# A four-layer decoder: the two cross attentions with heads of 8, one over the softmax sums by ScalarE with a Newton step, and small copies moved between engines

## The chip, the cores and the metric

The kernel runs on one core of one Trainium2 chip. The metric is the device time of one execution in microseconds (us); lower is better. The engines of the core are TensorE (PE in the profile), VectorE (DVE), ScalarE (ACT), GpSimd (POOL) and SyncE (SP).

## The reference

A pre-norm decoder of four layers works on x of 16 sequences x 256 tokens x 128 features and a context of 16 x 64 x 128. Each layer adds a self attention, a cross attention and a feed-forward block. Only two of the twelve blocks are touched, L0_xattn and L2_xattn, both with 16 heads of 8:

```python
# L0_xattn: queries from x, keys and values from the context
q = lora_linear(x, Wq, bq, Aq, Bq)          # 16 heads of 8
k, v = split(lora_linear(feature, Wf, bf, Af, Bf))
att = where(tril(ones(256, 64)), q k^T / sqrt(8), -inf)
y = softmax(att) v;  out = lora_linear(y, Wp, bp, Ap, Bp)

# L2_xattn: the same without mask or biases, q and k times a table, and a router
rw = x . router_w;  top_w, top_idx = top_k(rw, 64)
att = softmax((q * f(pos)) (k * f(pos))^T / sqrt(8)) v
out[top_idx] = (att out_w) * top_w          # 0 for the other tokens
```

All is float32. The kernel computes L2_xattn for all 256 tokens and multiplies each with its router score, or with 0 when 64 or more tokens of the sequence rank above it.

## The kernel before, in words

Both blocks are built by `cross_attention_small` with the helper class `Cross`. The program of each engine is written out by hand. A loop over `phases` is a software pipeline: in one phase the norm belongs to sequence n+3, the projection of queries (`ph.tokens`) to n+2, the search for the row maxima (`ph.rows`) to n+1, scores, exponentials and values (`ph.quads`) to n, and the division and output projection (`ph.late`) to n-1. One phase therefore does one sequence of 256 queries, and each block has 16 sequences. There is no planner: the order of the calls in each engine's loop is the order of its queue. Engines meet through semaphores.

Matmul results that are read once go through two alternating PSUM banks, `m.work[0]` and `m.work[1]`. `Order.open` (L90) gives the next bank to TensorE and makes it wait until the bank's reader has released it; `Order.wait` makes the reader wait for the result. In a phase of L0_xattn TensorE opens eight: xT, rows 0, q, rows 1, rows 2, out, rows 3, mT. In L2_xattn there is a ninth, `router`, after q, so there the banks swap roles from phase to phase.

What happens in one phase, for the sequence parts named above:

- `pe_unit`/`dve_unit` (L1537, L1554): four times, TensorE multiplies queries with the key slots `Ks` (32 rows per head group, 4 copies of the keys, each masked to one head) and VectorE reduces the maximum over the keys (TENSOR_REDUCE, L1559). Units 0 and 2 use the head groups 0 and 1, that is rows 0 to 63 of the array, units 1 and 3 rows 64 to 127.
- `dve_pair`, `pe_max`, `dve_max` (L1562 to L1585): VectorE writes the negated maxima as two bf16 parts, TensorE transposes them (L1579), VectorE copies the transposed block into `mT` (L1585).
- `pe_turn_tokens`, `act_turn_tokens` (L254, L262): TensorE transposes the normalised tokens, ScalarE copies them into `xT`. `pe_query` (L1518) waits for that copy. ScalarE (L0, L1522) or VectorE (L2, L1527) takes the queries.
- `dve_slots` (L1534): VectorE writes the key slots with one multiplication of 128x256.
- `pe_scores`, `act_probs` (L1598, L1607, L1616): in two steps TensorE adds the maxima and the scores in `st_bank`, ScalarE takes the exponential of 128x1024. The second step waits for the first exponential, since there is one `st_bank`. Step 0 uses head groups 0 and 1, step 1 groups 2 and 3.
- `pe_values`, `dve_values`, `pe_out`, `dve_out`: products with V and with ones (the sums) go to `o_banks`; VectorE takes the reciprocal of the sums (L1645) and multiplies (L1646); TensorE projects (L1653); VectorE adds to X.
- In L2 `route` (L1721) makes 128 equal rows of the router scores, ScalarE copies them to `rows` (L1783). `own_scores` (L1823, L1825) picks for each token its own score: a product with the identity of 128x256 and a reduction. `ranks` (L1830 to L1839) counts how many tokens lie above. VectorE's order is: late division, unit 0, query, slots, unit 1, norm statistics, own scores, unit 2, normalise, ranks, output, unit 3, pair, mT copy.
- The norm's root is made by GpSimd (L243, L244) between the statistics and `normalise` (L1817).

`link` is a semaphore wait for the instruction just issued on the same engine.

## Time and profile before

| | us |
|---|---|
| median of 3 runs | 5868.64 |
| lowest and highest run | 5863.0, 5894.31 |
| profiled execution, its time | 5880.57 |
| profiled execution, its span | 5878.8 |
| L0_xattn, steady loop of phases | 559.5 to 713.0 of the span |
| L2_xattn, steady loop of phases | 4064.5 to 4283.0 of the span |

The span runs from the first to the last instruction of the profiled execution. 1.8 us of that execution's time lie outside its span. Mean granted TensorE clock of the span: 0.937 of full speed. Rows of a timeline have the start from the beginning of the span, then the duration.

### The profile page before, as it was taken

The page shows a single profiled execution, that of the slowest core. Times are in us where ns is not written, and L with a number is a line of the kernel's source. Part 1 is how long each engine was busy: PE and PEld are TensorE (multiplying, and loading weights), DVE is VectorE, ACT ScalarE, POOL GpSimd, SP SyncE. Part 2 cuts the span into 40 slices and gives each one's busy share as a digit, 9 for nine tenths or more (in the row PEclk, how much of TensorE's full clock was granted, in tenths as well). Part 3 has the DMA queues.
Part 4 walks back from the last instruction along what each step waited for, and adds up shares of the span by engine and source line. Part 5 has one row for each costly group of instructions (what it writes and reads, how often), then busy time and mean ns, then how long its engine had stood idle before and what let it go on. Part 6 is the DMA issues. An engine that isn't in the chain of part 4 may idle for free. (4 is left out here: it accounts for less than half of the span.)

```text
span 5878.8 us, 73229 instructions
## 1 busy us (share of the span) xinstructions
PE 5267.8 (90%) x28002; PEld 2835.2 (48%) x28002; DVE 3004.5 (51%) x6282; ACT 2224.0 (38%) x3896; POOL 1000.2 (17%) x1428
## 2 busy tenths in 40 slices
PE   6998799997998899999979978887889967998999
PEld 2454444443554455555543345554434346885443
DVE  4664633334775555555535546665755433445442
ACT  2332254442443444444434335551133212434443
POOL 1221100001222233333330024441000000000000
PEclk9998999997998999999989989997689968999999
DMA  2000000000000000000000000000000000000000
GB/s 76 1 1 1 1 0 1 0 1 17 1 1 1 1 1 1 1 1 1 1 17 1 1 35 1 1 1 1 1 1 1 18 29 1 1 1 1 1 1 15
DMA packets 9879, 34.57 MB, mean 6 GB/s; under 512 B 1196, under 2 KB 6828, under 8 KB 8516
## 3 DMA queue, kind: packets, MB, share of 16 engines
q1 hardware_dynamic: 8784, 28.17, 1.3%
q8 instruction: 223, 3.65, 0.3%
q10 hardware_dynamic: 756, 1.80, 0.1%
q14 instruction: 116, 0.95, 0.1%
HBM read 27.87 MB, written 2.10 MB: 5 GB/s over the span
## 5 line engine op out<-in xcount | busy, mean ns | idle before, releaser
L2887 PE MATMUL expert_sum<-hidden,L_ffn_weights 128*128 128x512 f32 (+1 forms) x1600 | 839.3, 612 | 1.5 <-DVE hidden L3055 1.4
L3055 DVE TENSOR_TENSOR hidden<-hidden,weight_wide 128x512 f32<-128x512 f32 (+1 forms) x736 | 501.3, 690 | 627.8 <-ACT hidden L2970 582.6
L2970 ACT ACTIVATE hidden<-hidden_up,L_ffn_weights 128x512 f32<-128x512 f32 x576 | 395.3, 687 | 590.6 <-PE hidden_up L2868 590.5
L2868 PE MATMUL hidden_up<-tokens_T,L_ffn_weights 128*128 128x512 f32 x1152 | 587.6, 598 | 0.9 <-ACT hidden L2970 0.9
L2887 PEld LDWEIGHTS expert_sum<-hidden,L_ffn_weights 128*128 128x128 f32 (+1 forms) x1600 | 280.8, 190 | 309.4 <-issue 282.6
L2868 PEld LDWEIGHTS hidden_up<-tokens_T,L_ffn_weights 128*128 128x128 f32 x1152 | 220.6, 193 | 274.6 <-issue 248.2
L2073 ACT ACTIVATE probs_T<-scores_T 128x1024 f32<-128x1024 f32 (+1 forms) x256 | 236.0, 922 | 279.4 <-PE scores_T L2061 278.4
L786 ACT ACTIVATE probs_T<-scores_T 128x1536 f32<-128x1536 f32 x128 | 185.7, 1451 | 396.1 <-PE scores_T L768 396.1
L3043 DVE TENSOR_TENSOR hidden<-hidden_up,gate 128x512 f32<-128x512 f32 (+1 forms) x224 | 154.5, 690 | 315.3 <-ACT gate L2965 314.7
L718 DVE TENSOR_REDUCE negmax<-work 128x4 f32<-128x1024 f32 (+1 forms) x192 | 233.2, 1218 | 137.2 <-PE work L709 137.0
L2113 PE MATMUL values<-probs_T,V 128*64 128x256 f32 (+1 forms) x2048 | 251.5, 366 | 50.6 <-ACT attn_out_T L2142 48.9
L2965 ACT ACTIVATE gate<-hidden_up 128x512 f32<-128x512 f32 (+1 forms) x224 | 133.5, 597 | 411.4 <-PE hidden_up L2865 407.1
L2095 POOL TENSOR_TENSOR probs_added<-probs_T 128x512 f32<-128x512 f32 x128 | 168.8, 1318 | 681.7 <-ACT probs_T L2073 644.1
L768 PE MATMUL scores_T<-Q_slots,QK_T 32*128 32x512 f32 x768 | 278.1, 620 | 0.0
L2012 DVE TENSOR_REDUCE negmax<-work 128x2 f32<-128x640 f32 x256 | 199.0, 819 | 127.7 <-PE work L1983 127.7
L705 PE MATMUL work<-K_slots,QK_T 32*128 32x512 f32 x768 | 256.9, 666 | 7.3 <-DVE negmax L718 7.3
L2061 PE MATMUL scores_T<-QT,KT 64*128 64x256 f32 (+1 forms) x2048 | 251.1, 364 | 12.9 <-ACT probs_T L2073 8.8
L2864 PE MATMUL hidden_up<-tokens_T,L_ffn_weights 128*128 128x512 f32 (+1 forms) x448 | 233.2, 602 | 6.5 <-DVE hidden L3043 6.4
L2865 PE MATMUL hidden_up<-tokens_T,L_ffn_weights 128*128 128x512 f32 (+1 forms) x448 | 231.3, 598 | 0.0
L2061 PEld LDWEIGHTS scores_T<-QT,KT 64*128 64x128 f32 x2048 | 187.9, 188 | 75.4 <-issue 40.5
L2459 DVE TENSOR_REDUCE square_sums<-squares 128x16 f32<-128x1024 f32 (+2 forms) x144 | 144.4, 1003 | 147.8 <-ACT squares L2402 147.8
L243 POOL TENSOR_SCALAR rstd<-mean_var 128x2 f32<-128x2 f32 (+1 forms) x136 | 31.4, 231 | 1103.7 <-DVE mean_var L228 796.1
(444 smaller groups left out, 9517.5 us busy)
## 6 DMA issues: line engine op xcount, KB each, us to landing
L_ffn_weights<-L_ffn_weights_dram SPq DMA_DIRECT2D x1, 5244.0 KB, 17.3
L_ffn_weights<-L_ffn_weights_dram SPq DMA_DIRECT2D x1, 4184.0 KB, 17.6
L_ffn_weights<-L_ffn_weights_dram SPq DMA_DIRECT2D x1, 3108.0 KB, 14.5
L_ffn_weights<-L_ffn_weights_dram SPq DMA_DIRECT2D x1, 2276.0 KB, 8.3
L_xattn_weights<-L_xattn_weights_dram SPq DMA_DIRECT2D x1, 2124.0 KB, 8.2
L_xattn_weights<-L_xattn_weights_dram SPq DMA_DIRECT2D x1, 2115.0 KB, 7.7
out_dram<-X SPq DMA_DIRECT2D x1, 2048.0 KB, 8.7
L_attn_weights<-L_attn_weights_dram SPq DMA_DIRECT2D x1, 1184.5 KB, 5.3
```

The source lines that it names most:

```text
L705: nc.tensor.matmul(bank[:, a * 512:(a + 1) * 512], self.QK[g, bi, 0, t * P:(t + 1) * P], self.Ks[g, j0:j0 + nj, 0:nk], start=True, stop=False)
L718: nc.vector.tensor_reduce(own, bank[:, :].rearrange("p (a j k) -> p a j k", a=2, k=nk), AX.X, ALU.max).then_inc(order.free(("rows", fi, u) ...
L768: return nc.tensor.matmul(m.st_bank[:, bank, :], self.QK[self.group(g), bi, 1, q0:q0 + P], self.Qs[self.group(g), bi, j:j + nj, q0:S], sta ...
L2061: last = nc.tensor.matmul(m.st_bank[:, a, c:c + nq], self.kt(bi, p, a, k0, P), self.QT[self.half(a), bi, p, q0:q0 + nq], start=not self.ct ...
L2073: nc.scalar.activation(self.PT[:, n % 3, :, 0:cols], m.st_bank[:, :, 0:cols], ACT.Exp, scale=self.scale).then_inc(m.sem.exp_done, 1)
L2113: last = nc.tensor.matmul(m.o_bank[self.half(a), q0:q0 + nq], self.V[:, bi, x, h * self.HD:(h + 1) * self.HD], self.PT[:, n % 3, a, c:c + ...
L2864: nc.tensor.matmul(m.up_banks[2 * (j % 2)][0:x.rows, :], x.gate, mine, start=True, stop=True)
L2865: nc.tensor.matmul(m.up_banks[2 * (j % 2) + 1][0:x.rows, :], x.up, mine, start=True, stop=True).then_inc(sem.hidden_full, 1)
L2868: nc.tensor.matmul(m.up_banks[j % 4][0:x.rows, :], x.up, mine, start=True, stop=True).then_inc(sem.hidden_full, 1)
L2887: nc.tensor.matmul(m.y_banks[g % 2][:, :], x.down, hidden[0:x.rows, j % RING, :], start=c == 0 and down_bias is None, stop=c == N - 1).the ...
L2970: nc.scalar.activation(hidden[0:x.rows, j % RING, :], m.up_banks[j % 4][0:x.rows, :], x.act, bias=0.0 if x.bias is None else x.bias).then_ ...
L3055: nc.vector.tensor_tensor(own, own, wide[0:x.rows, n % 3, :], ALU.mult).then_inc(sem.scaled, 1)
```

## The change

Four things move in both blocks or in L2_xattn. (1) One over the sums: ScalarE computes exp(-ln(sum)) in two linked instructions at the start of its phase, VectorE refines it with a Newton step and multiplies: three linked instructions in place of the reciprocal and the product. VectorE does this after unit 0 in place of before it. A table set with both functions is preloaded when the block begins. (2) The key slots are written by ScalarE in four instructions of 128x64 per sequence, after the first exponential (and, in L2, the copy of the router rows). (3) The copy of the transposed maxima goes from VectorE to ScalarE, as the last of ScalarE's phase. (4) In L2 TensorE turns the first row of `rows` into columns with two one-row transposes, and VectorE copies 128x2 of them, in place of the product with the identity and the reduction. This opens a tenth work bank, `own`, between rows 1 and rows 2.

```diff
@@ Cross.__init__
+        self.log = sb("log_sum", [P, S], F32)
+        self.fix = sb("sum_correction", [P, S], F32)
+        m.nc.scalar.preload_act_table_set("natural_log_exp_and_others")
-    def dve_slots(self, dve, order, ph):
+    def act_slots(self, act, order, ph):
...
+        for j in range(4):
+            last = m.nc.scalar.activation(self.Ks[:, n, j, :], self.kT[:, n * SC:(n + 1) * SC], ACT.Identity,
+                                          scale=m.slots[:, j:j + 1])
+        last.then_inc(m.sem.heads_ready, 1)
@@ dve_pair
+        if ph.rows.n:
+            order.copied(dve, ("mT", ph.rows.n - 1))
-    def dve_max(self, dve, order, ph):
+    def act_max(self, act, order, ph):
...
+        self.m.nc.scalar.copy(self.mT[:, ph.rows.bi, :], bank[:, 0:S]).then_inc(order.free(name), 1)
@@ dve_values
-        dve.wait_ge(m.sem.pv_done, self.STEPS * (ph.late.n + 1))
+        dve.wait_ge(m.sem.r_ready, ph.late.n + 1)
-        link(nc.vector.reciprocal(self.R[:, :], o[:, S:2 * S]))
-        nc.vector.tensor_tensor(self.On[:, :], o[:, 0:S], self.R[:, :], ALU.mult).then_inc(m.sem.o_free, 1)
+        link(nc.vector.tensor_tensor(self.fix[:, :], o[:, S:2 * S], self.R[:, :], ALU.mult))
+        link(nc.vector.scalar_tensor_tensor(self.fix[:, :], self.fix[:, :], -2.0, self.R[:, :], ALU.add, ALU.mult))
+        nc.vector.scalar_tensor_tensor(self.On[:, :], o[:, 0:S], -1.0, self.fix[:, :], ALU.mult, ALU.mult
+                                       ).then_inc(m.sem.o_free, 1)
+    def act_values(self, act, link, ph):
+        act.wait_ge(m.sem.pv_done, self.STEPS * (ph.late.n + 1))
+        if ph.late.n:
+            act.wait_ge(m.sem.o_free, ph.late.n)
+        link(nc.scalar.activation(self.log[:, :], m.o_banks[ph.late.bi][:, S:2 * S], ACT.Ln))
+        nc.scalar.activation(self.R[:, :], self.log[:, :], ACT.Exp, scale=-1.0).then_inc(m.sem.r_ready, 1)
@@ TensorE's loop, between pe_scores(ph, 1) and pe_unit(ph, 2)
+                        if ph.tokens and router:
+                            order.copied(pe, ("router", ph.tokens.n))
+                            bank = order.open(pe, ("own", ph.tokens.n))
+                            for t in range(QT):
+                                last = nc.tensor.transpose(bank[:, t:t + 1], rows[0:1, t * P:(t + 1) * P], m.ident[0:1, 0:1])
+                            last.then_inc(sem.work_full, 1)
@@ ScalarE's loop
                     for ph in phases:
+                        if ph.late:
+                            heads.act_values(act, link, ph)
                         if ph.tokens:
                             act_turn_tokens(m, act, order, ("xT", ph.tokens.n), QT)
...
+                        if ph.tokens:
+                            heads.act_slots(act, order, ph)
                         if ph.quads:
                             heads.act_probs(act, ph, 1)
+                        if ph.rows:
+                            heads.act_max(act, order, ph)
@@ VectorE: own_scores, and its loop
                     def own_scores(ph):
+                        bank = order.wait(dve, ("own", ph.tokens.n))
+                        nc.vector.tensor_copy(score[:, ph.tokens.n * QT:(ph.tokens.n + 1) * QT], bank[:, 0:QT]
+                                              ).then_inc(order.free(("own", ph.tokens.n)), 1)
+                        order.copied(dve, ("own", ph.tokens.n))
                         order.copied(dve, ("router", ph.tokens.n))
-                        link(nc.vector.tensor_tensor(own[:, :, :], rows[:, :].rearrange("p (t q) -> p t q", q=P),
-                                                     m.ident[:, :].unsqueeze(1).broadcast_to([P, QT, P]), ALU.mult))
-                        link(nc.vector.tensor_reduce(score[:, ph.tokens.n * QT:(ph.tokens.n + 1) * QT], own[:, :, :], AX.X, ALU.add))
...
+                        if ph.rows:
+                            heads.dve_unit(dve, order, ph, 0)
                         if ph.late:
                             heads.dve_values(dve, link, ph)
-                        if ph.rows:
-                            heads.dve_unit(dve, order, ph, 0)
...
-                        if ph.tokens:
-                            heads.dve_slots(dve, order, ph)
...
-                            heads.dve_max(dve, order, ph)
```

## Rows read from the trace of the kernel before

**Rows 1.** The page, part 1: busy time of each engine.
```profile
PE 5267.8 (90%) x28002; PEld 2835.2 (48%) x28002; DVE 3004.5 (51%) x6282; ACT 2224.0 (38%) x3896; POOL 1000.2 (17%) x1428
```
**Rows 2.** Windows (start:end, length, busy time per engine, PEclk): both loops, three single phases.
```profile
559.50:713.00 153.50, 130.65 (x1278) 67.62 (x1280) 106.25 (x255) 40.80 (x55) 19.90 (x36) 1.00 0.01 1
4064.50:4283.00 218.50, 191.12 (x1228) 100.09 (x1228) 154.71 (x388) 40.18 (x56) 12.14 (x24) 0.66 0.00 1
...
542.91:558.58 15.67, 15.04 (x86) 6.39 (x87) 5.22 (x16) 2.91 (x4) 1.66 (x3) 0.50 0.00 0
...
4079.31:4092.21 12.90, 8.79 (x84) 4.84 (x85) 11.30 (x29) 2.70 (x4) 1.01 (x2) 1.00 0.01 1
4108.19:4124.27 16.08, 13.93 (x84) 7.27 (x85) 11.31 (x29) 2.81 (x4) 1.01 (x2) 0.64 0.00 0
```
**Rows 3.** Timeline of L0_xattn, the start of one phase.
```profile
569.49 0.28 PE L1579 MATMUL work<-identb,negmax_pair 128*128 128x128 bf16 x2 [0.66 <-DVE negmax_pair L1570]
...
569.81 0.29 DVE L1585 COPY negmax_T<-work 128x256 bf16<-128x256 bf16 x1 [0.38 <-PE work L1579]
570.02 1.75 DVE L1645 RECIPROCAL one_over_sum<-values 128x256 f32<-128x256 f32 x1
570.04 0.38 ACT L262 ACTIVATE xT<-work 128x256 f32<-128x256 f32 x1 [3.40 <-PE work L254]
...
571.11 0.60 PE L1518 MATMUL work<-xT,L_xattn_weights 128*128 128x256 f32 x2
```
**Rows 4.** Timeline of L2_xattn, middle of a phase at half clock.
```profile
4116.03 0.69 DVE L1559 TENSOR_REDUCE negmax<-work 128x8 f32<-128x512 f32 x1 [3.74 <-PE work L1547]
...
4116.21 0.80 PE L1547 MATMUL work<-K_slots,QT 32*128 32x256 f32 x2
...
4117.06 1.06 PE L1607 MATMUL scores_T<-QT,K_slots 32*128 32x256 f32 x4
...
4117.31 0.39 DVE L1823 TENSOR_TENSOR router_own<-router_rows,ident 128x256 f32<-128x256 f32 x1
...
4117.87 0.71 POOL L244 TENSOR_TENSOR rstd<-rstd,minus_half 128x2 f32<-128x2 f32 x1
...
4118.29 0.69 DVE L1559 TENSOR_REDUCE negmax<-work 128x8 f32<-128x512 f32 x1
...
4118.90 0.59 DVE L1817 TENSOR_SCALAR xn<-X,mean_var,rstd 128x128 f32<-128x128 f32 x2
```
**Rows 5.** Timeline of L2_xattn, a phase at full clock.
```profile
4079.31 0.28 PE L1579 MATMUL work<-identb,negmax_pair 128*128 128x128 bf16 x2 [1.86 <-DVE negmax_pair L1570]
...
4080.70 0.70 PE L1518 MATMUL work<-xT,L_xattn_weights 128*128 128x256 f32 x2
...
4084.07 0.69 DVE L1559 TENSOR_REDUCE negmax<-work 128x8 f32<-128x512 f32 x1 [0.77 <-PE work L1547]
```
**Rows 6.** VectorE's groups in L2_xattn by shape (busy us, mean ns | idle before).
```profile
L1834 DVE SCALAR_TENSOR_TENSOR more<-router_rows,router_score,same 128x256 f32<-128x256 f32 x32 | 14.1, 482 | 0.6
...
L1646 DVE TENSOR_TENSOR attn_out_T<-values,one_over_sum 128x256 f32<-128x256 f32 x16 | 6.8, 424 | 0.5
...
L1839 DVE SCALAR_TENSOR_TENSOR router_score<-rank,router_score 128x2 f32<-128x2 f32 x16 | 2.6, 160 | 0.6
```
**Rows 7.** ScalarE's groups from 4020 to 4320 us by shape.
```profile
L262 ACT ACTIVATE xT<-work 128x256 f32<-128x256 f32 x16 | 6.1, 384 | 88.9 <-PE work L254 88.9
...
L2941 ACT COPY logits<-work 128x64 f32<-128x64 f32 x1 | 0.2, 213 | 3.7 <-PE work L2830 3.7
```
**Rows 8.** Timeline of ScalarE in L1_attn: a linked logarithm and exponential.
```profile
1442.03 0.23 ACT L1008 ACTIVATE ms_log<-ms 128x40 f32<-128x40 f32 x1
1442.29 0.24 ACT L1009 ACTIVATE inverse_roots<-ms_log 128x40 f32<-128x40 f32 x1
1442.43 0.91 ACT L1026 COPY V<-qkv 128x32 f32<-128x32 f32 x7
```
**Rows 9.** The line that preloads the table set in L1_attn.
```profile
L914 ACT ACT_TABLE_LOAD  x1: 1283/1283/1283, 1387.6 to 1387.6; - x1
```

More of the change, by code:

```diff
@@ L1528, in dve_query @@
                                        ).then_inc(order.free(("q", ph.tokens.n)), 1)
-    def dve_slots(self, dve, order, ph):
-        m, n, shape = self.m, ph.tokens.n, [P, 4, SC]
+    def act_slots(self, act, order, ph):
+        m, n = self.m, ph.tokens.n
         if n == 0:
-            order.copied(dve, "k")
-        m.nc.vector.tensor_tensor(self.Ks[:, n, :, :], self.kT[:, n * SC:(n + 1) * SC].unsqueeze(1).broadcast_to(shape),
-                                  m.slots[:, :].unsqueeze(2).broadcast_to(shape), ALU.mult).then_inc(m.sem.heads_ready, 1)
+            order.copied(act, "k")
+        for j in range(4):
+            last = m.nc.scalar.activation(self.Ks[:, n, j, :], self.kT[:, n * SC:(n + 1) * SC], ACT.Identity,
+                                          scale=m.slots[:, j:j + 1])
+        last.then_inc(m.sem.heads_ready, 1)
     def pe_unit(self, pe, order, ph, u):
@@ L1580, in pe_max @@
         last.then_inc(m.sem.work_full, 1)
-    def dve_max(self, dve, order, ph):
+    def act_max(self, act, order, ph):
         name = ("mT", ph.rows.n)
-        bank = order.wait(dve, name).bitcast(BF16)
-        self.m.nc.vector.tensor_copy(self.mT[:, ph.rows.bi, :], bank[:, 0:S]).then_inc(order.free(name), 1)
+        bank = order.wait(act, name).bitcast(BF16)
+        self.m.nc.scalar.copy(self.mT[:, ph.rows.bi, :], bank[:, 0:S]).then_inc(order.free(name), 1)
     def pe_scores(self, pe, order, ph, s):
@@ L1642, in dve_values @@
         m, nc = self.m, self.m.nc
-        dve.wait_ge(m.sem.pv_done, self.STEPS * (ph.late.n + 1))
+        dve.wait_ge(m.sem.r_ready, ph.late.n + 1)
         o = m.o_banks[ph.late.bi]
-        link(nc.vector.reciprocal(self.R[:, :], o[:, S:2 * S]))
-        nc.vector.tensor_tensor(self.On[:, :], o[:, 0:S], self.R[:, :], ALU.mult).then_inc(m.sem.o_free, 1)
+        link(nc.vector.tensor_tensor(self.fix[:, :], o[:, S:2 * S], self.R[:, :], ALU.mult))
[3 more added lines that the diff above has]
+    def act_values(self, act, link, ph):
+        m, nc = self.m, self.m.nc
+        act.wait_ge(m.sem.pv_done, self.STEPS * (ph.late.n + 1))
[3 more added lines that the diff above has]
+        nc.scalar.activation(self.R[:, :], self.log[:, :], ACT.Exp, scale=-1.0).then_inc(m.sem.r_ready, 1)
     def pe_out(self, pe, order, ph, w):
@@ L1688, in cross_attention_small @@
             rows = sb("router_rows", [P, S], F32)
-            own = sb("router_own", [P, QT, P], F32)
             score = sb("router_score", [P, B * QT], F32)
@@ L1769, in _ @@
                 def _(act):
+                    link = Chain(act, sem.act_step)
                     held.wait(act)
```

## The prediction
> **What bounds the kernel now.** The page's part 1 says that TensorE is busy for 90% of the span and VectorE for 51% [rows 1], but that is a mean over twelve blocks, and the change is in two of them. So the next view is the windows of their steady loops [rows 2]. L0_xattn takes 153.5 us between 559.5 and 713.0, all at full clock. Its phases repeat every 10.76 us. L2_xattn takes 218.5 us for 15 phases, 14.57 each, at a mean granted clock of 0.66 of full speed. A phase there takes 12.90 us when the clock stays at its upper level (2.4 GHz) and 16.08 when it is mostly at the lower (1.2 GHz).
>
> Then the timelines, to see which wait ends last. I count from T, the start of the transposes of the maxima (L1579), the point where a phase closes.
>
> In L0 TensorE sets the period. The trace shows it idle for 0.66 us before T, for VectorE's pair [rows 3], and otherwise in order through its list. VectorE's reciprocal of 1.75 us follows T at once and its end releases nothing that TensorE is waiting for: the query product (L1518) starts at T + 1.62 (571.11 - 569.49), after unit 0, while the tokens' copy by ScalarE runs from T + 0.55 (570.04).
>
> In L2 the period is TensorE's stretch from T to the end of unit 1, and then VectorE's unbroken chain from the reduction of unit 1 to the pair. In the phase of T = 4108.19 [rows 2] the first is 7.84 us (the reduction starts at 4116.03 [rows 4]) and the second 8.24. At full clock the first is 4.76 (4084.07 - 4079.31 [rows 5]), and there TensorE stood for 1.86 us before T, waiting for the pair [rows 5]. So in L2 VectorE's work behind unit 1 is worth its full length, and work ahead of unit 1 only if TensorE waits for it. The reciprocal and the key slots lie ahead of unit 1.
>
> **The change part by part.** *One over the sums.* VectorE loses 1.75 + 0.42 and gains a product of 0.42 and two three-operand instructions of 0.48 each [rows 3, 6], 1.4 us with two link gaps of some 0.03. It saves 0.8 us per phase, but on work that lies before unit 1. In L0 this is worth nothing. Reducing unit 0 earlier lets TensorE start unit 1 earlier, but its second score step waits for the first exponential anyway.
>
> ScalarE gains two linked instructions right behind T, and the copy into `xT`, for which the query product waits, now stands behind them and behind the copy of the maxima. This is the new price. The maxima reach the copying engine at T + 0.32 (569.81 [rows 3]). A 128x256 ScalarE instruction takes 0.38 [rows 7]. An instruction that doesn't wait starts some 0.09 before the end of the one ahead (1442.29 + 0.24 against 1442.43), and a linked one 0.03 after it (1442.03 + 0.23 against 1442.29) [rows 8]. The logarithm of 128x256 isn't in the trace. From below it costs 0.38 as the copy, from above 0.42 (0.23 for 40 columns [rows 8] plus 216 columns at 0.89 ns, the slope between the 64 and the 256 columns of rows 7, (384 - 213)/192). I take 0.40 for it and for the exponential. So: maxima copied from T + 0.32, ln from T + 0.60 to 1.00, exp from 1.03 to 1.43, `xT` from 1.34 to 1.72, query product from T + 1.79 (0.06 for the semaphore).
>
> *Maxima copied by ScalarE.* 0.38 in place of 0.29 [rows 3, 7]: unit 0 waits for that bank, so it and the query behind it can't start before they did plus 0.08.
>
> Together: in L0 the query moves from T + 1.62 to 1.79, +0.17 in the 12 phases of that pattern (T from 569.5 to 687.9), and +0.08 in 4 more: +2.4 us. In L2 the query stood at T + 1.39 in 7 phases that were at full clock there (4080.70 - 4079.31 [rows 5]), and at about T + 2.0 in the others, where unit 0 at half clock covers all but the 0.08. The 7 lose up to 0.40. At full clock 0.1 of it comes back, since TensorE there also waited for VectorE before the router product and unit 1, and VectorE is now earlier. 7 x 0.33 + 9 x 0.08 = +3.0 us.
>
> *Key slots by ScalarE.* VectorE loses one instruction ahead of unit 1, worth nothing. ScalarE gains four of 128x64. From below one costs 0.21, as the copy of that size, from above 0.38, as one of 256 columns [rows 7], so 0.8 to 1.5 us in all; I take 1.0. They run between the two exponentials and are needed a phase later. ScalarE is busy for 40.8 of 153.5 us in L0's loop [rows 2], so it idles for 7.9 us of each phase there, and more in L2: that is the cover. Should the second exponential's scores come before they are done, it would be late by what is left, at most 1.5 us. In the first phase of each block they stand before unit 0 of the first sequence with about a microsecond to spare. 0.
>
> *Own scores by TensorE.* VectorE loses 0.98 us (4117.31 to 4118.29 [rows 4]) from the chain that counts and gains a copy of two columns, 0.16 [rows 6] and a wait for itself of 0.04. But of these 0.78 us only part arrives. The reduction of unit 2 then ends early, and `normalise` has to wait for GpSimd's root, which ends at 4117.87 + 0.71 = 4118.58, 0.32 before `normalise` starts today (4118.90 [rows 4]). With a semaphore of 0.05 the gain is at most 0.27. Unit 2 must also wait for the bank that the reduction of unit 1 frees (the tenth bank makes them share one), so it starts at about 4116.8 in place of 4116.21 and ends near 4118.0. The reduction of unit 2 would then end at 4118.7, a gain of 0.24. At full clock I work out 0.17 in the same way. 15 phases x 0.22 = -3.3 us. The two transposes themselves are some 0.3 to 0.6 us of TensorE in a stretch where it later waits 1.86 [rows 5]: covered.
>
> *Ends.* In the last phase of each block nothing overlaps: 1.75 + 0.42 becomes ln, exp and 1.4 us, +0.15 each, +0.3. *Preloading:* one load of 1.28 us per block [rows 9] while ScalarE waits for the first products: 0.
>
> Here the Trainium skill warns. "ScalarE: Activation LUTs", section "What ACT_TABLE_LOAD costs", has 1.28 us for a load and some 2.66 for a switch of sets with its drain, and "Table sets: the hidden batching unit" says that one set has both functions. The load agrees with 1283 ns in rows 9, and the stage of rows 8 agrees with the shared set.
>
> Sum: +2.4 (L0) + 3.0 - 3.3 (L2) + 0.3 = +2.4 us. On the profiled execution's 5880.57 that is 5883.0. Its time lies 11.9 above the median of the runs shown, so for the median I say 5868.64 + 2.4 = 5871.
>
> **The rivals.** *Own transposes stuck behind the scores (slower, small).* If they don't pass the second score step, they start after 4118.12 (4117.06 + 1.06 [rows 4]), need about 0.5, and unit 2, which shares their rows of the array, ends some 1.2 later, at 4119.85. Its reduction starts 1.6 us later than today's 4118.29. In the 13 phases that are at half clock at that place: +21, and the 3.3 saved is lost: 5895. Against it: unit 2, issued behind the whole score step, starts at 4116.21 while that step's last products start at 4117.06 or later [rows 4]. 
>
> *L2 at full clock (faster).* The clock there switches between its levels, and the change shifts the idle time before T. With all 15 phases like the one of 12.90, plus 0.30 and minus 0.17, they take 13.03 in place of 14.57: -23, so 5848. For it: L0 holds full clock at nearly the same work. Against it: in the 12.90 phase TensorE still idles 1.86 us before T [rows 5], and the new wait for `xT` lies right behind it.
>
> *L2 at half clock throughout:* 16.08 + 0.08 - 0.24 = 15.92 in place of 14.57: +20, 5891.
>
> *L0 loses full clock (slower; the other side).* TensorE's idle time in a phase grows by 0.25 on the 1.60 that it has ((153.5 - 130.65) us over 14.27 phases [rows 2]). A phase at half clock took 15.67 [rows 2], 4.9 more. Break-even with no other effect is the first phase lost; 6 phases are past 0.5%, all 12 are +59: 5901 to 5930. Against it: the clock held through 153 us, and 0.25 is little.
>
> *Tables alternate (the change doesn't do what it says).* Two loads in each of 30 phases, 2.57 us each on the way to `xT`: +77 and more, 5948. Against it: L1_attn runs such a pair in each of its 16 phases (one stands in rows 8), and the line that preloads its set has one load in all [rows 9].
>
> **How the numbers follow.** Forecast 0.50 (its own range 5862 to 5882), own transposes stuck 0.12, L2 at full clock 0.13, L2 at half clock 0.09, L0 loses the clock 0.12, tables 0.03, rest 0.01. What a measurement can tell from no change is about 0.5%, 29 us. The full-clock case reaches 29 us only with luck in the runs, of which one stood at 5894 and two at 5863 and 5869; I give faster 0.10. Slower takes most of the L0 case, the tables and a little of the two around +20: 0.15. Same: 0.75. The range runs from beyond the full-clock case to half of the L0 case: 5842 to 5910.
>
> **What would show it.** In L0: a period of 10.9 to 11.0, `xT` copied from T + 1.34, the query product at T + 1.79. In L2: `normalise` waits for GpSimd's root, the period at full clock is about 13.0, and the own transposes start with the second score step. No reciprocal, and one table load per block. I am wrong if PEclk in either loop differs by over 0.1 from rows 2, if the query product isn't bound by `xT`, or if VectorE's chain behind unit 1 shrinks by over 0.3 us.

## The result, and the profile after

The changed kernel takes 5909.2 us (median of 11 runs, 5900.8 to 5918.9) against 5885.5 for the kernel before on the same chip (11 runs, 5862.3 to 5908.3): the ratio is 1.0047, with a 95% interval of 1.0033 to 1.0062. It is slower, by 19 to 36 us, where I had forecast +2.4. The profiled execution took 5903.31 us with a span of 5901.6. A second measurement, late in the study, gave 1.0037 [1.0021, 1.0053].

The page's part 1 of the changed kernel, which answers to [rows 1]: VectorE lost 54 us of work, ScalarE gained 63, TensorE gained 20 without new work worth that much. A TensorE that is busier with the same products is one at a lower clock: the mean granted clock of the span is 0.934 of full speed, where it was 0.937.

```profile
PE 5288.0 (90%) x28034; PEld 2840.3 (48%) x28034; DVE 2950.1 (50%) x6234; ACT 2287.4 (39%) x4122; POOL 996.9 (17%) x1428
```

Windows of the changed kernel, with the columns of [rows 2]: L0's loop; L2's loop; two phases of L0; one phase of L2 at full clock and one at half clock.

```profile
559.50:713.00 153.50, 130.16 (x1230) 64.99 (x1230) 82.94 (x235) 64.43 (x144) 19.84 (x36) 0.97 0.00 1
4082.60:4286.00 203.40, 177.24 (x1118) 92.78 (x1118) 119.85 (x345) 61.30 (x143) 11.15 (x24) 0.66 0.00 1
579.60:594.78 15.18, 13.57 (x91) 6.36 (x91) 6.21 (x18) 4.88 (x11) 1.65 (x3) 0.66 0.01 2
594.78:605.82 11.04, 9.28 (x90) 4.64 (x90) 6.21 (x18) 4.82 (x11) 1.65 (x3) 1.00 0.00 0
4257.61:4270.57 12.96, 9.10 (x86) 5.05 (x86) 9.29 (x27) 4.61 (x11) 0.93 (x2) 1.00 0.01 2
4113.69:4129.97 16.28, 13.96 (x87) 7.28 (x87) 9.32 (x27) 4.73 (x11) 0.93 (x2) 0.64 0.01 2
```

A phase of L0 takes 11.05 in place of 10.76. One of them, the phase of 579.60, is at half clock for part of its length (PEclk 0.66) and takes 15.18. In L2 a full-clock phase takes 12.96 (before 12.90) and a half-clock phase 16.28 (before 16.08).

The timeline of L0 in the changed kernel, start of the phase of T = 594.78 (T is the start of L1586, L1579 before). It answers to [rows 3]. ScalarE now has four instructions in a row, and `xT` is the last: it starts at T + 1.33, where it stood at T + 0.55. The query product (L1521) follows it at T + 1.84, before at T + 1.62, and TensorE waited for `xT`.

```profile
594.78 0.29 PE L1586 MATMUL work<-identb,negmax_pair 128*128 128x128 bf16 x2 [0.65 <-DVE negmax_pair L1577]
...
595.10 0.37 ACT L1592 COPY negmax_T<-work 128x256 bf16<-128x256 bf16 x1 [4.61 <-PE work L1586]
595.37 0.39 ACT L1663 ACTIVATE log_sum<-values 128x256 f32<-128x256 f32 x1
...
595.79 0.42 ACT L1664 ACTIVATE one_over_sum<-log_sum 128x256 f32<-128x256 f32 x1
596.11 0.36 ACT L262 ACTIVATE xT<-work 128x256 f32<-128x256 f32 x1
596.59 0.30 PEld L1521 LDWEIGHTS work<-xT,L_xattn_weights 128*128 128x128 f32 x2 [0.23 <-ACT xT L262]
596.62 0.67 PE L1521 MATMUL work<-xT,L_xattn_weights 128*128 128x256 f32 x2
```

The timeline of L2 in the changed kernel, middle of a half-clock phase, which answers to [rows 4]. TensorE does the two transposes of the router's own scores (L1760) at 4121.80, together with the second score step. But VectorE's copy of them (L1853) waits 0.81 and starts at 4123.79, just after the last products of that score step end (4123.06 + 0.64 = 4123.70).

```profile
4121.61 0.69 DVE L1564 TENSOR_REDUCE negmax<-work 128x8 f32<-128x512 f32 x1 [3.44 <-PE work L1552]
...
4121.80 0.37 PE L1760 MATMUL work<-ident,router_rows 1*128 1x1 f32 x2
...
4123.06 0.64 PE L1614 MATMUL scores_T<-QT,K_slots 32*128 32x256 f32 x2
...
4123.79 0.16 DVE L1853 COPY router_score<-work 128x2 f32<-128x2 f32 x1 [0.81 <-PE work L1552]
4123.98 0.69 DVE L1564 TENSOR_REDUCE negmax<-work 128x8 f32<-128x512 f32 x1
...
4124.59 0.59 DVE L1847 TENSOR_SCALAR xn<-X,mean_var,rstd 128x128 f32<-128x128 f32 x2
```

ScalarE's and VectorE's groups between 4020 and 4320 us in the changed kernel, by shape. They answer to [rows 6, 7]: busy us, mean ns, then idle time before. One table load stands in this block.

```profile
L1538 ACT ACTIVATE K_slots<-kT,slots 128x64 f32<-128x64 f32 x64 | 17.0, 339 | 0.0
L1664 ACT ACTIVATE one_over_sum<-log_sum 128x256 f32<-128x256 f32 x16 | 6.7, 416 | 0.5
L1663 ACT ACTIVATE log_sum<-values 128x256 f32<-128x256 f32 x16 | 6.2, 390 | 3.9 <-PE values L1641 3.9
L1592 ACT COPY negmax_T<-work 128x256 bf16<-128x256 bf16 x16 | 6.0, 372 | 88.9 <-PE work L1586 88.9
...
L1456 ACT ACT_TABLE_LOAD x1 | 1.3, 1283 | 18.7 <-PEq L128 18.7
```
```profile
L1653 DVE SCALAR_TENSOR_TENSOR sum_correction<-sum_correction,one_over_sum 128x256 f32<-128x256 f32 x16 | 6.8, 425 | 0.5
...
L1853 DVE COPY router_score<-work 128x2 f32<-128x2 f32 x16 | 2.5, 156 | 11.3 <-PE work L1552 11.2
```

Where the 22.8 us of span went, counted from the first to the last product or activation of each block: L0_xattn 200.7 to 208.9 (+8.2), L2_xattn 266.2 to 270.0 (+3.8). L0_ffn, which the change doesn't touch, 627.2 to 630.0 (+2.8), and L1_attn, untouched too, 472.9 to 483.4 (+10.5). That makes 25.3. L1_xattn, untouched as well, was 1.4 shorter (1176.2 to 1174.8), the load at the start 0.7 and L0_attn 0.4. All other blocks and the gaps between them agree within 0.4.

### The profile page after: what moved, and what is told of

Read it like the earlier page. It is cut to its first block and busy times, and to the rows that moved or that the text cites. A ratio compares the mean times of both kernels' runs of the same rounds, so it can differ in the third digit from the quotient of the medians.

```text
span 5901.6 us, 73518 instructions
## 1 busy us (share of the span) xinstructions
PE 5288.0 (90%) x28034; PEld 2840.3 (48%) x28034; DVE 2950.1 (50%) x6234; ACT 2287.4 (39%) x4122; POOL 996.9 (17%) x1428
```

## The experiments

For each run stand below its median, the ratio to the kernel before with its 95% interval in brackets and, from its trace, the length of a steady phase. My theory after the result: ScalarE's queue holds up `xT`, and everything in L0 follows from that; and in L2 the own transposes don't give what I expected, since their end is told too late. The rival: the key slots or the new table set cost something, or the whole difference is a matter of where the clock happens to stand.

### ScalarE's queue in front of `xT`

The first run issues the logarithm and exponential a half phase earlier, at the end of the phase before.

```diff
-                        if ph.late:
-                            heads.act_values(act, link, ph)        # start of the phase
...
+                            heads.act_values(act, link, ph.quads)  # end of the phase before
```

> The changed kernel, with the logarithm and exponential of the sums issued ahead of the copy of the maxima in ScalarE's queue (end of the phase) in place of behind it. Theory A (queue order: the copy of the maxima holds back ln and exp, and they hold back the token copy): the token copy starts again near T + 0.6, the L0 query product at T + 1.70, the L0 period falls from 11.05 to 10.84 (only the 0.08 of the slower copy is left), L0_xattn takes 201 to 203 us in place of 208.9; the whole about 5 us under the changed kernel, more if no phase of L0 loses the clock. Rival B (the clock: less busy VectorE or TensorE loses full clock whatever the order): the period at full clock still falls, but phases at half clock stay as frequent, L0 near 206 to 209. Rival C (ScalarE's added work as such): nothing moves.

5890.9 us (12 runs), ratio to the kernel before 1.0007 [0.9991, 1.0023]. L0_xattn takes 202.3 and its phase 10.83. Timeline of this run in L0: `xT` is back at T + 0.59 and the query at T + 1.70.

```profile
569.20 0.42 ACT L1664 ACTIVATE one_over_sum<-log_sum 128x256 f32<-128x256 f32 x1
...
569.36 0.29 PE L1586 MATMUL work<-identb,negmax_pair 128*128 128x128 bf16 x2 [0.64 <-DVE negmax_pair L1577]
...
569.68 0.37 ACT L1592 COPY negmax_T<-work 128x256 bf16<-128x256 bf16 x1
569.95 0.39 ACT L262 ACTIVATE xT<-work 128x256 f32<-128x256 f32 x1
```

In L2 at half clock the logarithm and exponential come so late that they run just ahead of the maxima's copy and delay that (16.40 per phase), at full clock they don't (12.62). I had expected 5 us less than the changed kernel; the median came out 18 lower. The traces place it: L0_xattn is 6.6 and L2_xattn 9.9 us shorter than in the changed kernel, which is all of the 16.5 us between the two spans. So the order of one queue alone carries the phase of L0 from 11.05 to 10.83.

The second takes the other half of the queue away: the maxima are copied by VectorE again, the rest is the changed kernel.

```diff
-        bank = order.wait(act, name).bitcast(BF16)
-        self.m.nc.scalar.copy(self.mT[:, ph.rows.bi, :], ...)
+        bank = order.wait(dve, name).bitcast(BF16)
+        self.m.nc.vector.tensor_copy(self.mT[:, ph.rows.bi, :], ...)
```

> The changed kernel with the copy of the maxima back on VectorE. Theory A: ln and exp need no maxima and start as soon as the values are done, before T, so they end before the tokens are turned; the token copy is back at T + 0.55, unit 0 isn't held by 0.08, L0 period 10.76 as before the change, L0_xattn 200 to 202 us, L2 period at full clock 12.7 to 12.8. So two edits that are harmless alone cost together. Rival (ln and exp cost by themselves on the path): token copy at T + 1.0 or later, L0 period 10.95 or more.

5877.9 us (12 runs), 0.9988 [0.9973, 1.0004]. L0_xattn 200.9, phase 10.75; L2_xattn 263.0, full-clock phase 12.53, where I had expected 12.7 to 12.8. The timeline of this run in L2 shows what the prediction had not seen: the logarithm needs no place behind T. It starts by itself when the sums are there, three microseconds before T, while ScalarE has nothing to do. `xT` follows T by 0.86, as it does before at half clock. `normalise` (L1845) waits for GpSimd's root, as forecast.

```profile
4125.67 0.60 DVE L1845 TENSOR_SCALAR xn<-X,mean_var,rstd 128x128 f32<-128x128 f32 x2 [0.29 <-POOL rstd L244]
...
4127.89 0.38 ACT L1663 ACTIVATE log_sum<-values 128x256 f32<-128x256 f32 x1 [2.64 <-PE values L1641]
...
4128.30 0.42 ACT L1664 ACTIVATE one_over_sum<-log_sum 128x256 f32<-128x256 f32 x1
...
4131.04 0.39 PE L1586 MATMUL work<-identb,negmax_pair 128*128 128x128 bf16 x2 [3.22 <-DVE negmax_pair L1577]
...
4131.47 0.29 DVE L1592 COPY negmax_T<-work 128x256 bf16<-128x256 bf16 x1 [0.49 <-PE work L1586]
...
4131.90 0.38 ACT L262 ACTIVATE xT<-work 128x256 f32<-128x256 f32 x1 [3.18 <-PE work L254]
```

In the changed kernel the maxima's copy stands ahead of the logarithm in ScalarE's program. That copy waits for T, so the logarithm, ready long before, waits behind it.

Then each of the two parts alone on the kernel before. Part 1, one over the sums (its working, short):

```diff
-        link(nc.vector.reciprocal(self.R[:, :], o[:, S:2 * S]))
-        nc.vector.tensor_tensor(self.On[:, :], o[:, 0:S], self.R[:, :], ALU.mult)
+        link(nc.vector.tensor_tensor(self.fix[:, :], o[:, S:2 * S], self.R[:, :], ALU.mult))
+        link(nc.vector.scalar_tensor_tensor(self.fix[:, :], self.fix[:, :], -2.0, self.R[:, :], ALU.add, ALU.mult))
+        nc.vector.scalar_tensor_tensor(self.On[:, :], o[:, 0:S], -1.0, self.fix[:, :], ALU.mult, ALU.mult)
...
+        link(nc.scalar.activation(self.log[:, :], m.o_banks[ph.late.bi][:, S:2 * S], ACT.Ln))
+        nc.scalar.activation(self.R[:, :], self.log[:, :], ACT.Exp, scale=-1.0)
```

> The kernel before with part 1 alone: ln and exp on ScalarE, the Newton step on VectorE behind unit 0. Theory A (part 1 is harmless without the copy of the maxima ahead of it): ln starts before T, token copy at T + 0.55, L0 period 10.76, L0_xattn 200 to 202 us, L2 period at full clock 12.6 to 12.9 and at half clock 16.08 to 16.1; the whole within 0.2% of before, median 5870 to 5890. Rival (ln and exp are what costs): the L0 period is 10.95 or more, the median 5895 or more.

5869.1 us (10 runs), 0.9965 [0.9948, 0.9981]: the phase of L0 is 10.75, that of L2 at full clock 12.73. A repeat:

> Part 1 alone, once more: the direct gain in its blocks was 3 us (all in L2), the median 19 us below before. If the rest goes with the kernel: L1_attn at 467 again and the median 15 to 20 us below before; if by chance: a median 0 to 10 us below before.

5878.6 (12 runs), 0.9991 [0.9976, 1.0006]. Both stand at or below the kernel before. Part 3 alone, the maxima by ScalarE:

```diff
-        bank = order.wait(dve, name).bitcast(BF16)
-        self.m.nc.vector.tensor_copy(...)
+        bank = order.wait(act, name).bitcast(BF16)
+        self.m.nc.scalar.copy(...)
```

> The kernel before with part 3 alone: the copy of the maxima by ScalarE. Theory A (alone it costs only its own 0.08 us): L0 period 10.84, token copy at T + 0.59, L2 full clock 12.98, half clock 16.16; L0_xattn about 202 us; the whole +2 to +4 us, median 5880 to 5893. With part 1 alone at no cost, the 31 us between the changed kernel and the one with the copy back on VectorE would be an interaction and not a sum. Rival (part 3 alone carries the loss): L0 period 11.0, median 5900 or more.

5893.4 (12 runs), 1.0011 [0.9992, 1.0029]. L0 10.83, L2 12.80 at full and 16.16 at half clock. I had expected 12.98 at full clock: a miss on the better side. So in L0 one part costs nothing (10.75), the other 0.07 per phase, and both together 0.29. The price is the order of the two in one queue: with the logarithm first it is 10.83 again, as with the copy alone.

### The own scores

Own scores by VectorE again (its product with `ident` and the sum), the rest as changed:

```diff
-                            for t in range(QT):
-                                last = nc.tensor.transpose(bank[:, t:t + 1], rows[0:1, t * P:(t + 1) * P], m.ident[0:1, 0:1])
...
+                        link(nc.vector.tensor_tensor(own[:, :, :], rows..., m.ident..., ALU.mult))
+                        link(nc.vector.tensor_reduce(score[...], own[:, :, :], AX.X, ALU.add))
```

> The changed kernel with the own scores by VectorE as before (product with the identity and reduction, no own transposes, nine work banks). Theory A (the tiny transposes are executed at once but their semaphore is only raised when the score step ahead of them has ended, so VectorE waits and the 0.78 us saved are lost): VectorE's chain from the reduction of unit 1 to T goes from 8.36 back to 8.24 at half clock, the L2 period at half clock from 16.27 to 16.16, L2_xattn at most 2 us shorter, L0 unchanged. Rival (the own transposes are worth what VectorE saves): the L2 period grows by 0.5 to 0.8, L2_xattn by 8 to 12 us.

5900.4 (12 runs), 1.0028 [1.0014, 1.0042]. L2_xattn takes 270.0, which is within the 267.2 to 270.0 of the changed kernel's three traces; a phase takes 13.14 at full clock (changed 12.96) and 16.16 at half clock (changed 16.27). So the own scores save 0.18 in a phase at full clock and cost 0.11 in one at half clock, and a block that is mostly at half clock gains nothing.

The own transposes in front of the second score step, where nothing queued before them can hold back their end:

```diff
-                        if ph.quads:
-                            heads.pe_scores(pe, order, ph, 1)
                         if ph.tokens and router:      # own transposes
...
+                        if ph.quads:
+                            heads.pe_scores(pe, order, ph, 1)
```

> The changed kernel with the own transposes ahead of the second score step in TensorE's queue. Theory A (semaphores come in program order): VectorE finds the scores ready, no wait of 0.8 us before the two-column copy; the chain from unit 1 to T shrinks by 0.2 to 0.4 us at half clock (the root by GpSimd and unit 2 are next), L2_xattn 3 to 6 us shorter than in the changed kernel. At full clock TensorE may wait 0.1 us longer for the router rows. Rival (the wait is for unit 2's bank or for the transposes' own execution): VectorE waits as before and L2 stays at 270.

5899.3 (12 runs), 1.0015 [1.0000, 1.0031]; L2_xattn 269.6, half-clock phase 16.19. The copy no longer waits, but the reduction of unit 2 that follows it now waits 0.88 for its unit, and starts 2.29 after the reduction of unit 1, as it did before (2.26). I had expected 3 to 6 us: a miss. Unit 2, which is queued behind the same products, comes too late for VectorE to gain by the earlier copy.

Both mends together (maxima by VectorE, own transposes ahead of the score step):

```diff
-        bank = order.wait(act, name).bitcast(BF16)
+        bank = order.wait(dve, name).bitcast(BF16)
...
-                        if ph.quads:
-                            heads.pe_scores(pe, order, ph, 1)
                         if ph.tokens and router:      # own transposes
...
+                        if ph.quads:
+                            heads.pe_scores(pe, order, ph, 1)
```

> The changed kernel with both repairs: copy of the maxima by VectorE, own transposes ahead of the second score step. Theory A: L0 period 10.75, L2 at half clock 16.11 (16.19 less the 0.08 that moving the transposes gave), at full clock 12.5; L2_xattn 261 to 264 us; median 5868 to 5882. Rival (the repairs hinder each other, since TensorE waits for the router rows at the earlier place): half clock 16.3 or more, median 5885 or more.

5876.6 (12 runs), 0.9977 [0.9959, 0.9996]. The phases are as expected (16.11, 12.53); the block, 266.3 where I expected 261 to 264, is not. Its 14 steady phases took 212.6 us together, 212.1 in the run with only the maxima mended and in the kernel before; most of the rest lies in the closing phase (11.41 against 9.93) and behind it.

### What is late in L2: the ranks

With both mends TensorE still stands 3.22 us before T in L2 at full clock (T = 4212.50 of the last run), waiting for VectorE's pair. Behind the reduction of unit 1 VectorE spends 2.7 us on the ranks of the tokens. In the kernel before, the phase of [rows 5], they run from 4087.36 to 4090.06:

```profile
4087.36 0.87 DVE L1830 SCALAR_TENSOR_TENSOR same<-router_rows,router_score,L_xattn_weights 128x256 f32<-128x256 f32 x2
4088.26 0.88 DVE L1834 SCALAR_TENSOR_TENSOR more<-router_rows,router_score,same 128x256 f32<-128x256 f32 x2
4089.18 0.69 DVE L1838 TENSOR_REDUCE rank<-more 128x2 f32<-128x512 f32 x1
4089.90 0.16 DVE L1839 SCALAR_TENSOR_TENSOR router_score<-rank,router_score 128x2 f32<-128x2 f32 x1
```

On top of both mends I moved them to the start of the next phase, where VectorE waits for unit 0 and unit 1: the comparison before the reduction of unit 0, the rest behind the query.

```diff
+                        past = phases[i - 1] if router and phases[i - 1].tokens else None
+                        if past:
+                            compare(past)
...
+                        if past:
+                            choose(past)
...
-                        if ph.tokens and router:
-                            ranks(ph)
```

> As the last, and the ranks of L2 move from VectorE's chain behind unit 1 to the start of the next phase, where VectorE waits for TensorE (comparisons ahead of unit 0, choice behind the query). Theory A (in L2 only VectorE's work behind unit 1 is on the path): the chain loses 2.7 us; at full clock the period falls to about 11 to 11.5 us, at half clock TensorE becomes the bound at 15.2 to 15.7; TensorE idles less, so full clock is held more often; L2_xattn 225 to 250 us in place of 263, median 5840 to 5865. Rival (VectorE's total work bounds L2): the period stays at 12.5 and 16.1, median as the last kernel's.

5828.9 (6 runs, 5819 to 5852), 0.9887 [0.9865, 0.9909]. That is below the 5840 to 5865 that I expected. L2_xattn takes 208.3 in place of 266.2. Of 14 steady phases 11 take 10.68, at full clock; two take 12.77 and the first 14.60. In the timeline of this run TensorE waits 0.64 before T, as in L0, and VectorE does the comparisons (L1859, L1863) beside unit 0:

```profile
4119.78 0.28 PE L1586 MATMUL work<-identb,negmax_pair 128*128 128x128 bf16 x2 [0.64 <-DVE negmax_pair L1577]
...
4120.31 0.87 DVE L1859 SCALAR_TENSOR_TENSOR same<-router_rows,router_score,L_xattn_weights 128x256 f32<-128x256 f32 x2
...
4121.21 0.88 DVE L1863 SCALAR_TENSOR_TENSOR more<-router_rows,router_score,same 128x256 f32<-128x256 f32 x2
...
4122.01 0.68 DVE L1564 TENSOR_REDUCE negmax<-work 128x8 f32<-128x512 f32 x1
...
4125.11 0.68 DVE L1564 TENSOR_REDUCE negmax<-work 128x8 f32<-128x512 f32 x1
...
4127.67 0.60 DVE L1845 TENSOR_SCALAR xn<-X,mean_var,rstd 128x128 f32<-128x128 f32 x2 [0.29 <-POOL rstd L244]
```

The same move on the kernel before, without any part of the change (the edit above, with its reciprocal behind the ranks):

> The kernel before with one edit in L2: the ranks move to the start of the next phase, and there the late division goes behind the choice. Nothing of the change is in it. Theory A (VectorE's chain behind unit 1 is the path of L2, and full clock follows when TensorE stops idling ahead of T): L2 period 11 to 11.6 at full clock (2.4 us of work behind unit 1 gone, but the reciprocal of 1.75 now delays unit 1's reduction), full clock in most phases, L2_xattn 212 to 225 us in place of 266, median 5835 to 5850. Rival (the change's lighter VectorE is needed for it): L2_xattn over 240 us.

5864.0 (12 runs), 0.9959 [0.9942, 0.9976]; L2_xattn 239.8. Full-clock phases take 11.93, but about every second one fell to half clock (15.4). I had expected 5835 to 5850 and 212 to 225 for the block; 239.8 is what the rival said, that the lighter VectorE is needed for more. With part 1 added, but nothing else of the change:

```diff
-        link(nc.vector.reciprocal(self.R[:, :], o[:, S:2 * S]))
+        link(nc.scalar.activation(self.log[:, :], m.o_banks[ph.late.bi][:, S:2 * S], ACT.Ln))
+        nc.scalar.activation(self.R[:, :], self.log[:, :], ACT.Exp, scale=-1.0)
...
+                            compare(past)
...
+                            choose(past)
```

> Part 1 alone with the ranks moved to the start of the next phase. With nothing of the change the moved ranks gave an L2 period of 11.93 us at full clock, with parts 1, 2 and 4 it was 10.68, both with the copy of the maxima by VectorE. Theory (VectorE's total now bounds L2 at full clock, 11.93 being its work): part 1 takes 0.8 us of VectorE's, parts 2 and 4 another 0.4 and 0.8, so this one has 11.0 to 11.3 and L2_xattn 215 to 235 us; median 5835 to 5860. Rival (TensorE bounds at 10.7): 10.7 and 208 us, as with all parts.

5830.6 (6 runs), 0.9909 [0.9886, 0.9933]; a full-clock phase takes 11.04, L2_xattn 222.8. So once the ranks stand ahead of unit 1, the 0.8 us that part 1 saves VectorE are worth something: the full-clock phase falls from 11.93 to 11.04 and the block by 17. The medians, 5829 and 5831, agree, but the two traces don't say that the rest of the change is worth nothing: the block is 222.8 here and 208.3 there, and this trace has the short form of an untouched block (L1_attn at 466.7 in place of 483.4, next section).

### How much of it is chance

L1_attn, which no kernel here changes, took 472.9 us in the first trace of the kernel before and 483.4 in that of the changed kernel. Was it shifted by the change only because it began later? Two runs put a delay (one and five reciprocals of 1.75 us on VectorE) behind L0_xattn of the kernel before:

```diff
+            with nc.Block() as block:
+                @block.vector
+                def _(dve):
+                    for _ in range(1):    # 5 in the second
+                        link(nc.vector.reciprocal(idle[:, :], m.minus_half[:, 0:S]))
```

> The kernel before with a pure delay between L0_xattn and L0_ffn: one reciprocal of 128x256 on VectorE and a barrier, some 3 us. No block is changed. Theory D (when a block starts against the clock's own rhythm decides how long the untouched L1_attn and L0_ffn stay at half clock): L1_attn goes from 467 to 473 us to 483, and the median moves by more than the delay, to 5895 or more. Rival (a late start does nothing, L1_attn varies by chance from run to run): median 5887 to 5892 with the same wide spread as before.

> The same with five reciprocals, some 10 us: near the 8 us that the changed L0_xattn takes longer in its profile. Theory D: L1_attn at 483, median 5905 to 5915. Rival: median 5896, L1_attn as in the kernel before.

5892.5 and 5894.3 (12 runs each), ratios 1.0005 [0.9987, 1.0022] and 1.0009 [0.9993, 1.0026], spread over 36 and 30 us (29 runs of the kernel before, taken with them: 40 us). The two delays are 2.9 and 9.9 us of the traces, so there is no sign that a delay is worth more than itself, though the intervals leave room for 13 to 15 us. L1_attn took 483.4 and 476.7: the longer delay has the shorter block.

Then the two kernels again, unchanged; the first of these is a single profiled run:

> The changed kernel once more, for a second trace. L0 period 11.05, at half clock L2 16.27, at full clock 12.96. L0_xattn 205 (no phase loses full clock) to 213 us, L2_xattn 268 to 272. Theory D says nothing certain of L1_attn; if it is 483 again, a lasting and not a chance difference is the likelier.

> The kernel before, once more. If the untouched L1_attn goes with the kernel: 473 us in its trace. If it varies by chance: anything from 467 to 484. L0_xattn 200.7, L2_xattn 264 to 267. Median against before: no difference within 0.15%.

> The changed kernel, a third time. Chip: ratio to before 1.002 to 1.006. L0_xattn 205 to 209 us, L2_xattn 267 to 270 by the queue order. If L1_attn goes with the kernel: 483 again; if by chance, this may be 467.

The changed kernel: 5903.0, and 5907.3 (12 runs), 1.0037 [1.0021, 1.0053]. Its L0_xattn took 208.8 both times, its L2_xattn 267.2 and 269.5, its L1_attn 483.4 both times. The kernel before: 5890.5 (12 runs), 1.0004 [0.9986, 1.0021], with 200.4 in L0_xattn, 266.4 in L2_xattn, and now 483.3 in L1_attn. So L1_attn isn't fixed by the kernel. Over all 18 traces it took 466.7 to 466.9 in four, 472.9 and 476.7 in one each and 483.3 to 483.5 in twelve. L0_attn, which runs ahead of every changed instruction, was 10 to 14 us longer in three of the 18 (the second trace of the kernel before, the run with own scores by VectorE and the one with both mends and moved ranks), for a reason that no run here tests. Windows of L1_attn, of the kernel before, of the changed kernel, and of the repeat of part 1 alone; the last number but two is the granted clock:

```profile
1404.20:1877.00 472.80, 459.17 (x2960) 234.26 (x2960) 317.02 (x593) 177.87 (x378) 107.22 (x171) 0.93 0.00 1
```
```profile
1414.00:1897.40 483.40, 470.51 (x2960) 238.89 (x2960) 317.24 (x593) 177.92 (x378) 107.22 (x171) 0.91 0.00 1
```
```profile
1409.10:1875.80 466.70, 453.07 (x2960) 232.02 (x2960) 317.01 (x593) 177.87 (x378) 107.26 (x171) 0.95 0.00 1
```

The counts of instructions and the busy time of the other engines are the same; only TensorE's clock differs, 0.93, 0.91, 0.95.

## Why the prediction was wrong, step by step

The sum had +2.4 us; the medians differ by 24. Two of its terms failed: the clock in L0, which it put at nothing and which came with one slower phase of +4.1, and the own scores in L2, which it put at -3.3 and which gained nothing at half clock. The wait of the query for `xT` was right and too small (+4.1 for +2.4). The rest of the 24 us is open.

**The query in L0** (forecast +0.17 in 12 phases). The mechanism was right: `xT` at T + 1.34, as forecast, and the query bound by it. The size was not. The query came at T + 1.85 in place of 1.79 (the wait from `xT`'s end to the product is 0.15 where I had taken 0.06), and the phase grew by 0.29. The 0.06 beyond the query's own 0.23 are in the query itself: its two products take 0.60 in [rows 3] and 0.67 in the changed kernel, where TensorE stood until `xT` was there (why they take longer, no run tests), so they end at T + 2.51 in place of 2.22. 14 x 0.29 = +4.1, where the step said +2.4.

**L0 loses full clock** (a rival of 0.12, break-even at the first phase). This is the term that failed most: the sum had it at nothing. One phase in each of three traces of the changed kernel took 15.1 to 15.2 in place of 11.05: +4.1, and L0_xattn was 208.8 to 208.9 each time. Two more runs (own scores by VectorE, own transposes ahead) have the same program in L0. In the first one phase took 15.11 (block 209.5); in the second no phase fell, but the second and third stayed at half clock from the block's start and took 16.90 each (block 216.8). None of the 13 traces with `xT` at T + 0.55 to 0.59 and the query at T + 1.62 to 1.70 has either. The two go together; that the one causes the other is not shown, and why the clock falls in that one phase no run tests. I had treated it as all or nothing, "0.25 is little", when one phase was what came. With it the L0 block has +8.2.

**The own scores in L2** (forecast -0.22 in 15 phases, -3.3). This is the second term that failed. At full clock it was right: VectorE's stretch from the reduction of unit 1 to T is 12.96 - 5.01 = 7.95 against 8.14, -0.19 where I had -0.17, and `normalise` waits for GpSimd's root. At half clock wrong: the stretch grew, 8.36 against 8.24 (4129.97 - 4121.61). I argued from the starts of products [rows 4] that the own transposes overtake the score step, and they did (4121.80). But what releases VectorE is an end, and the copy started at 4123.79, behind the end of the step queued ahead of them. The rival "own transposes stuck behind the scores" had the right wait and the wrong price: it put 1.6 us on the reduction of unit 2, which came 2.37 after that of unit 1 in place of 2.26. Its sum, 5871 + 24, has the size of the measured loss, but that is chance: its wait cost 0.1 us per half-clock phase.
By the Trainium skill, "TensorE: Matmul & The Clock Gate", section "The mechanism", matmuls start and end in program order. For the end the trace now agrees, by the moment that the copy was released (4123.79, after 4123.70); for the start it doesn't (4121.80, ahead of products queued before it), and rows 4 had shown only starts.

**The query in L2** (forecast +3.0). At full clock the reduction of unit 1 moved from T + 4.76 to T + 5.01, +0.25 where I had +0.30, and the phase of 12.96 is within 0.07 of the forecast 13.03. At half clock +0.08 ahead of unit 1 came as forecast (7.92 against 7.84). But a step ahead of the prediction's sum was careless: the 218.5 us that I divided by 15 held the two short closing phases. The 14 steady ones took 15.15 each, not 14.57, and the half-clock rival was worth less than the 20 us that I gave it. In the changed kernel they took 15.66, 15.57 and 15.50 in the three traces. So they grew by 5 to 7 us together, where query and own scores were to cancel (3.0 - 3.3). 14 x 0.19 = 2.7 of it is what a half-clock phase lost; the kernel before also had two phases at full clock in each trace (12.90 and 12.91), the changed kernel one, one and none. The block grew by only 1.0 to 3.8, since its end ran at a higher clock (PEclk 0.69 to 0.84 behind the steady phases, before 0.55 and 0.60). That part is luck.

**Slots, tables, reciprocal, ends.** The slots took 0.34 each, near the upper bound of 0.38, and cost nothing: with them on ScalarE and the maxima on VectorE the phase of L0 is 10.75, as with the slots on VectorE and part 1 alone. The table set is loaded once in each of the two blocks, as forecast, and stays. The Trainium skill's rule on sets of functions ("ScalarE: Activation LUTs", section "Table sets: the hidden batching unit") and the trace agree (1283 ns, one load in the block). The reciprocal alone was worth 0 in L0 as forecast (10.75), and up to -0.17 in a full-clock phase of L2. The ends (+0.3) can't be read off: behind its last T the block of L0 took 14.25 and 13.10 in the two traces of the kernel before and 14.37 in the changed one.

**The sum.** Direct costs in the two blocks: 8.2 + 1.0 to 3.8 = 9 to 12 us. The medians differ by 24 (and 22 in the last measurement). The order of ScalarE's queue carries most of it: with only the logarithm moved ahead the ratio to the kernel before fell from 1.0047 to 1.0007, with only the maxima's copy taken away to 0.9988. But 10 to 15 of the 24 us aren't found in the two blocks and aren't settled. In the first pair of traces 10.5 stands in L1_attn, at a lower clock with the same work. The changed kernel showed 483.4 there in 3 of 3 traces, part 1 alone 466.7 in 2 of 2, and the kernel before both 472.9 and 483.3. Outside the two changed blocks the spans hold 5422 to 5426 us in the changed kernel and 5411 and 5433 in the kernel before. The delays gave no sign that a later start alone does it. That the change shifts the odds of that block is possible; that it does, no run here shows. My own signs of being wrong were too coarse to catch any of this: PEclk of the loops was 0.97 and 0.66, the query was bound by `xT`, and VectorE's chain didn't shrink by over 0.3. The base was off too: the three runs shown had a median of 5868.64, and 27 to 35 runs of the same kernel gave 5885 to 5889, with single ones from 5862 to 5912.

## What to carry to other kernels

When work is moved to an idle engine, look at what stands ahead of it and behind it in that engine's queue, not at the engine's idle share: a copy that waits for T held up a logarithm that was ready 3 us before, and both held up `xT`. Write the instruction that is ready first ahead of the one that waits. And ask which wait ends last in the slowest stretch before shortening anything: 0.8 us taken from VectorE ahead of unit 1 gave next to nothing until the 2.7 us behind unit 1 were moved out; the moved ranks alone were worth 0.4% (0.24 to 0.58), the two together 0.9% (0.67 to 1.14).

## What the runs showed of the hardware

- Here small products started ahead of ones queued before them, but the engine that waited for them was released behind the ends of those (copy at 4123.79 for transposes of 4121.80). With the transposes queued ahead of the score step the copy didn't wait.
- One phase of L0 that was partly at half clock (PEclk 0.66) cost 4.1 us (15.18 against 11.05), fourteen times the 0.29 that the late `xT` costs a phase. It went with the query 0.2 us later: 4 of the 5 traces with it have such a phase, the fifth has two wholly at half clock (16.90), the 13 without it have neither. That one causes the other isn't shown.
- A block with the same instructions took 466.7 to 483.4 us by the granted clock alone (0.95 to 0.91), and the block ahead of the change was 10 to 14 us longer in three of 18 traces, so 10 us between single traces of such a kernel say nothing until they are repeated.
